# A new joint order of five engines' programs in a fused two-layer kernel

## The diff under test

The five programs are written as calls of small functions, one for each step, and these calls are put in another order up to the first block of the second product. The waits that stood between the calls move into the functions they belong to; operations, tiles and transfers are the same. From the second block of the second product on, only the spelling of the loops differs on PE, ACT and DVE, and a few transfers change places on SP. The core of the diff:

```diff
 SP
-q0 q1 ids q2 q3 x0 x1 beta gamma q5 q4 q6 q7 spill_o(8) A_fc spill_o(9) spill(0) x2 spill_o(10) ...
+load_ids()
+load_q(0)
+load_q(1)
+load_x(0)
+load_q(2)
+load_gb()
+load_q(3)
+load_q(5)
+load_x(1)
+spill_o(8)
+load_q(4)
+spill_o(9)
+spill(0)
+load_q(6)
+load_q(7)
+spill_o(10)
+load_x(2)
+spill(1)
+load_afc()
...
 GpSimd
-keep(0..7) load_tile(2) keep(8..15) load_tile(3) wout lb keep(16..39) add_beta(0) rstd1(0) ...
+keep(0..10) load_tile(2) keep(11..17) load_tile(3) keep(18..21) load_wout() keep(22..36)
+add_beta(0) keep(37) keep(38) rstd1(0) rstd2(0) rstd1(1) add_beta(1) rstd1(2) keep(39) clear_la()
...
 TensorE
-w_out 0 8 1 9 2 10 11, trans(0), w_out 12 3, maxima(0), trans(1), w_out 13 4 14, trans(2),
-w_out 5 15, fold_fc 0 1, w_out 6, fold_fc 2 3, trans(3), w_out(7), fold_fc 4..7, trans 4 5
+w_out 0 8 1 9, halves of 2 and 10 in turn, 11, trans(0), w_out 12 3 13, maxima(0), trans(1),
+halves of 4 and 14 in turn, w_out 5 15, fold_fc(0), trans(2), fold_fc(1), w_out 6, fold_fc 2 3,
+w_out(7), fold_fc 4..7, trans 3 4
-fold_fc(n), fc_group in turn for n = 8..31, trans 6 and 7 after n = 15 and 19
+the same steps with one or two folds or groups at a time, trans 5 6 after n = 15, trans 7 after n = 19
 ScalarE
-evac_u(n), y_cast(n - 2) in turn; e_evac(8) y_cast(38) y_cast(39) e_evac(9) z_square(0) z_cast(0) ...
+evac_u runs up to four ahead of y_cast; y_cast(36) e_evac(8) e_evac(9) y_cast(37) z_square(0) z_cast(0)
+y_cast(38) e_evac(10) z_square(1) y_cast(39) e_evac(11) ...
 VectorE (a maximum is half a slice; slice.half)
-scan 0..39 with maxima 0.0 0.1 1.0 1.1 2.0 2.1 3.0 3.1 5.0 5.1 after scans 13 16 19 21 24 26 31 33 36 38;
-ln(0), maxima 4, ln(1), maxima 6 7, amax_all(0), ln_stat1(2), ln_gamma(2), scales(0), ln_add(2) ...
+scan 0..38 with maxima 0.0 0.1 1.0 1.1 2.0 2.1 3.0 after scans 17 19 24 29 32 36 38;
+ln_stat1(0), maxima 3.1 5.0 5.1, ln_gamma(0), ln_add(0), ln_stat1(1), scan(39), maximum 4.0,
+ln_gamma(1), maximum 4.1, ln_add(1), ln_stat1(2), ln_gamma(2), maxima 6 7, ln_stat1(3),
+amax_all(0), ln_add(2), ln_gamma(3), scales(0), ln_add(3) ...
```

More of the change, by code:

```diff
@@ L281, in _, with load_sv, load_bout @@
             def _(q):
[L282 to L285, removed]
-                def load_q(n):
+                def load_sv():
+                    q.dma_start(out=sv[:], in_=cvec).then_inc(d_const, 16)
+                def load_bout():
+                    q.wait_ge(c_nh, 2)
+                    for p in (0, 32, 64):
+                        q.dma_start(out=lnr[0][p:p + 1, :], in_=bout).then_inc(d_bout, 16)
@@ L407, in _ @@
                 spill(5)
                 load_p(0)
+                load_x(7)
                 load_p(1)
+                load_p(2)
+                load_again(12)
+                for i in range(3, 6):
+                    load_p(i)
                 spill(6)
[L411 to L420, removed]
@@ L456, in _ @@
[L456 to L459, removed]
+                load_again(30)
+                load_again(31)
+                load_x(8)
+                load_a(2)
+                store(0)
+                load_gb2()
+                load_o(8)
+                load_a(3)
+                store(1)
+                load_a(4)
+                load_o(9)
+                load_x(9)
@@ L460, in _ @@
+                spill(8)
+                store(2)
+                load_x(10)
                 load_a(5)
-                store(2)
-                spill(8)
-                load_o(9)
                 store(3)
[L465 to L479, removed]
+                for i in range(3):
+                    spill(9 + i)
+                    load_o(10 + i)
+                    load_x(11 + i)
+                for i in range(4):
+                    store(4 + i)
+                    load_a(6 + i)
+                spill(12)
+                load_o(13)
+                load_x(14)
+                spill(13)
+                load_o(14)
@@ L480, in _ @@
+                load_x(15)
                 spill(14)
@@ L482, in _ @@
                 spill(15)
[L483 to L491, removed]
+                for i in range(6):
+                    store(8 + i)
+                    load_a(10 + i)
+                store(14)
+                store_last()
                 q.wait_ge(d_out[0], 16 * 7)
@@ L602, in zb @@
                     g.tensor_tensor(a[:], a[:], bpb[:], ALU.add).then_inc(e_a, 1)
-                g.wait_ge(d_gb, 32)
+                load_win(0)
+                load_tile(-1)
+                for i in range(1, 5):
+                    load_win(i)
+                load_tile(0)
+                load_tile(1)
+                split_bias()
+                for i in range(11):
+                    keep(i)
+                load_tile(2)
+                for i in range(11, 18):
+                    keep(i)
@@ L605, in _ @@
+                load_tile(3)
+                for i in range(18, 22):
+                    keep(i)
+                load_wout()
+                for i in range(22, 37):
+                    keep(i)
                 add_beta(0)
+                keep(37)
+                keep(38)
                 rstd1(0)
+                rstd2(0)
+                rstd1(1)
                 add_beta(1)
-                rstd2(0)
-                g.memset(la[:], 0.0).then_inc(c_la, 1)
-                rstd1(1)
+                rstd1(2)
@@ L633, in _ @@
+                rstd1(5)
+                rstd2(3)
+                rstd2(4)
+                rstd1(6)
+                add_beta(6)
+                rstd2(5)
+                rstd2(6)
+                add_beta(7)
+                rstd1(7)
+                rstd2(7)
+                load_lb(1)
+                zb(0)
+                zb(1)
+                rstd3(0)
+                rstd3(1)
+                zb(2)
                 add_beta(8)
+                rstd3(2)
+                zb(3)
                 rstd1(8)
+                rstd3(3)
@@ L649, in _ @@
                 add_beta(13)
-                for b in range(4, 7):
-                    rstd3(b)
-                    zb(b + 2)
+                for i in range(3):
+                    rstd3(4 + i)
+                    zb(6 + i)
                 rstd3(7)
@@ L805, in proj, with proj_three @@
                     mm.then_inc(r_full, 1)
+                def proj_three(m, h):
+                    t.wait_ge(h_free, 2 * m + h + 1)
+                    for b in range(3):
+                        if m == 0 and h == 0:
+                            r_wait(b)
+                        mm = proj_mm(b, h, m, m == 0, m == NFCH - 1)
+                        if m == NFCH - 1 and h == 1:
+                            mm.then_inc(r_full, 1)
                 def proj_last(b):
@@ new lines, in _ @@
+                for i in range(2):
+                    w_out_h(i, 0)
+                    w_out_h(i, 1)
+                    w_out_h(8 + i, 0)
+                    w_out_h(8 + i, 1)
+                w_out_h(2, 0)
+                w_out_h(10, 0)
+                w_out_h(2, 1)
+                w_out_h(10, 1)
+                w_out_h(11, 0)
+                w_out_h(11, 1)
+                trans(0)
+                w_out_h(12, 0)
+                w_out_h(12, 1)
+                w_out_h(3, 0)
+                w_out_h(3, 1)
@@ L833, in _ @@
+                w_out_h(5, 0)
+                w_out_h(5, 1)
+                w_out_h(15, 0)
+                w_out_h(15, 1)
+                fold_fc(0)
+                trans(2)
                 fold_fc(1)
-                w_out(6)
+                w_out_h(6, 0)
+                w_out_h(6, 1)
                 fold_fc(2)
                 fold_fc(3)
+                w_out_h(7, 0)
+                w_out_h(7, 1)
+                for i in range(4, 8):
+                    fold_fc(i)
                 trans(3)
-                w_out(7)
@@ new lines, in _ @@
+                fc_group(0, 0, 0)
+                fold_fc(9)
+                fold_fc(10)
+                fc_group(0, 0, 1)
+                fc_group(0, 0, 2)
+                fold_fc(11)
+                fc_group(0, 0, 3)
+                fold_fc(12)
+                fold_fc(13)
+                fc_group(0, 1, 0)
+                fc_group(0, 1, 1)
+                fold_fc(14)
+                fc_group(0, 1, 2)
+                fc_group(0, 1, 3)
+                fold_fc(15)
+                trans(5)
@@ new lines, in _ @@
+                trans(6)
+                fold_fc(16)
+                fc_group(0, 2, 0)
+                fold_fc(17)
+                fc_group(0, 2, 1)
+                fc_group(0, 2, 2)
+                fold_fc(18)
+                fold_fc(19)
+                fc_group(0, 2, 3)
+                trans(7)
+                fold_fc(20)
+                fc_group(0, 3, 0)
+                fold_fc(21)
+                fold_fc(22)
+                fc_group(0, 3, 1)
+                fc_group(0, 3, 2)
@@ new lines, in _ @@
+                fold_fc(23)
+                fc_group(0, 3, 3)
+                for i in range(4):
+                    fold_fc(24 + i)
```

(367 more changed lines are left out.)

507 lines of the change are left out of this document (229 added, 278 removed).

## The program it belongs to

```python
h = jnp.einsum('bsd,ed->bse', x, W_in) + b_in
s = s * decay + B_p * xt          # scan over the sequence; y = C_p * s
out = jnp.einsum('bse,fe->bsf', y, W_out) + b_out
x = layernorm(x + layernorm(out) * gamma + beta)
scale = jnp.max(jnp.abs(w)) / 127          # for W_fc and for W_proj
wq = jnp.clip(jnp.round(w / scale), -128, 127) * scale
h = gelu(x @ (Wq_fc + 2 * B_fc @ A_fc).T + b_fc)
h = h @ (Wq_proj + 2 * B_proj @ A_proj).T + b_proj
return layernorm(x + h)
```

## The kernel as it stood

| what | value |
|---|---|
| time, median of 3 runs | 677.62 us (676.71 to 678.34) |
| span of the profiled execution, slowest core | 673.3 us (other cores 668.7 to 672.4) |
| granted TensorE clock, mean of that core | 0.984 |
| PE busy in the span | 619.3 us (92%) |
| DVE busy | 342.2 us (51%) |
| ACT busy | 283.9 us (42%) |
| POOL busy | 184.2 us (27%) |
| PE busy, DVE busy in 100 to 120 us | 12.49 us, 12.34 us, granted clock 0.83 |
| PE busy, DVE busy in 120 to 140 us | 19.90 us, 19.23 us |
| PE busy in 140 to 200 us | 51.85 us of 60 |
| PE busy in 450 to 600 us | 149.26 us of 150 |
| transfers | 102.99 MB, mean 153 GB/s; 344 GB/s in 100 to 120 us |

### Profiler output for the unedited kernel

How to read it: one execution, slowest core, us unless ns; L and a number is a source line. 1 busy time by engine, 2 the same in 40 slices (tenths; PEclk the granted TensorE clock), 3 DMA queues, 4 the chain that set the end, 5 groups by cost and what they waited for, 6 DMA issues and landing times.

```text
span 673.3 us, 8814 instructions; the slowest of 8 cores (668.7 to 673.3 us)
## 1 busy us (share of the span) xinstructions
PE 619.3 (92%) x2857; PEld 280.5 (42%) x2914; DVE 342.2 (51%) x365; ACT 283.9 (42%) x353; POOL 184.2 (27%) x225
## 2 busy tenths in 40 slices
PE   1899896889887998999999999999999999999995
PEld 0344342434333443444444444444444444444442
DVE  0649976986699997787663212243412222000232
ACT  1356652457798848932066610026650004441000
POOL 5314332444221000223342373234410233000130
PEclk9989997989899999999999999999999999999998
DMA  8999999766666889776634301224200211000111
GB/s 112 173 254 298 223 270 336 273 228 199 210 249 196 335 253 279 256 168 210 210 127 134 117 32 62 94 94 157 94 32 32 89 68 63 1 0 1 63 62 63
DMA packets 20498, 102.99 MB, mean 153 GB/s; under 512 B 2659, under 2 KB 2787, under 8 KB 17510
## 3 DMA queue, kind: packets, MB, share of 16 engines
q1 hardware_dynamic: 18582, 91.94, 40.2%
q0 software_dynamic: 1872, 10.49, 9.6%
HBM read 91.93 MB, written 20.97 MB: 168 GB/s over the span
## 4 chain that ended last, share of the span: by engine, by line
PE 74%; DVE 8%; issue 6%; DMA 4%; ACT 3%; POOL 2%; another core or an unknown queue 1%; DVEq 0%; POOLq 0%; ACTq 0%
PE pO L793 31%; PE pF L772 29%; PE pF L683 4%; DMA xr<-xTt 4%; PE pF L750 2%; PE pF L707 2%; DVE samax L1088 2%; PE pF L793 2%; DVE srb L1081 2%; ACT ub L910 2%; DVE wfc L1140 1%; PE pO L707 1%; PE pO L741 1%; PE pF L721 1%
## 5 line engine op out<-in xcount | busy, mean ns | idle before, releaser
L772 PE MATMUL pF<-ybuf,wfc 128*128 128x512 bf16 x1002 | 226.1, 380 | 1.2
L793 PE MATMUL pO<-wpj,G 128*128 128x512 bf16 x942 | 217.4, 379 | 2.1 <-DVE lnr L1205 1.2
L975 ACT ACTIVATE G<-pF,sv,sscal 128x512 bf16<-128x512 f32 x128 | 99.2, 775 | 200.4 <-PE pF L772 197.3
L772 PEld LDWEIGHTS pF<-ybuf,wfc 128*128 128x128 bf16 x1024 | 100.2, 98 | 120.3 <-issue 1.7
L793 PEld LDWEIGHTS pO<-wpj,G 128*128 128x128 bf16 x960 | 93.8, 98 | 113.8 <-issue 1.6
L1205 DVE SCALAR_TENSOR_TENSOR lnr<-pO,sscal,lnr 128x1024 f32<-128x1024 f32 x13 | 16.7, 1283 | 180.1 <-PE pO L793 171.0
L683 PE MATMUL pF<-xr,win 128*128 128x512 bf16 x314 | 74.4, 396 | 20.1 <-DMA xr<-xTt 16.8
L683 PEld LDWEIGHTS pF<-xr,win 128*128 128x128 bf16 x320 | 31.6, 101 | 62.3 <-issue 29.4
L599 POOL TENSOR_SCALAR lnr<-lnr,rs,nb 128x1024 f32<-128x1024 f32 x14 | 16.7, 1192 | 103.5 <-DMA lnr<-aspill 64.7
L1081 DVE TENSOR_TENSOR_SCAN srb<-decay,carry,ub 128x512 f32<-128x512 f32 x32 | 40.0, 1275 | 7.8 <-ACT ub L910 4.9
L910 ACT ACTIVATE ub<-pF,cbb,cb 128x512 bf16<-128x512 f32 x40 | 30.8, 769 | 30.7 <-PE pF L683 30.7
(11 more groups left out here) (104 smaller groups left out, 522.5 us busy)
## 6 DMA issues: line engine op xcount, KB each, us to landing
rawp<-wpjP SPq DMA_DIRECT2D x9, 2048.0 KB, 10.9
rawq<-wfcQ SPq DMA_DIRECT2D x8, 2048.0 KB, 30.5
rre<-wpjP SPq DMA_DIRECT2D x16, 512.0 KB, 17.2
lnr<-xtok SPq DMA_DIRECT2D x14, 512.0 KB, 4.6
aspill<-lnr SPq DMA_DIRECT2D x14, 512.0 KB, 3.6
lnr<-aspill SPq DMA_DIRECT2D x14, 512.0 KB, 3.3
yout<-lnr SPq DMA_DIRECT2D x13, 512.0 KB, 2.6
xr<-xTt POOLq DMA_DIRECT2D x5, 1024.0 KB, 18.8
```

The source lines that it names most:

```text
L772: mm = t.matmul(fb(n), qdst(q)[:, k, 128 * m:128 * m + 128], ybuf[tt][:, k, :], start=(k == 0), stop=(k == NCH - 1))
L793: return t.matmul(pR(b)[:, 512 * h:512 * h + 512], G[:, gslot(m), 128 * (b % 4):128 * (b % 4) + 128], pdst(m)[:, 512 * h:512 * h + 512], s ...
L975: s.activation(G[:, p, :], fb(n), AF.Gelu, bias=col(C_BFC, m), scale=sscal[:, 1:2]).then_inc(f_free, 1)
```

## On the chip

The kernel now needs 0.91% more time.

The changed kernel took 683.66 us (median), against 677.57 us before on the same chip: a ratio of 1.0091, 95% interval 1.0064 to 1.0119. The forecast was 667.5 us, with a range that ended at 679 us. Some executions, here one of 699.28 us beside 682.30, 682.30 and 685.03 us, fall into a slower state in which the cores of one die show a lower clock; the times in this document are medians of all executions, the ratios are of the others alone.

What follows compares the result with a forecast made beforehand. TensorE sets the pace, held up by VectorE, up to the second product's first block. Up to 11.6 us gained, less about 1.5 us, gives 10 us: 677.6 - 10 = 667.6 us; predicted 667.5 us, between 658 and 679 us.

Steps and rivals of the forecast that it cites:

- the gain before the first product, counted at 11.6 us: TensorE, up to the first product: 5.3 us eviction stop, most of 4.6 us on normalisations and 1.7 us of clock go.
- so what is won there stays to the end: After the first block of the second product nothing is reordered, so the 10 us won before it lasts.
- The 10 us before the first product: Net gain: up to 11.6 us on TensorE, less about 1.5 us for later token tiles and moved fold waits.
- VectorE's 10.15 us wait for the sixth slice: VectorE's stall before the maximum at 106.52 us, on the first weight's sixth slice; expected to go.
- 5.3 us on an eviction: TensorE's stop at 111.35 us, waiting on ScalarE's eviction; expected to go with VectorE's stall.
- the root of the stop: TensorE's first stop comes from the sixth slice's late transfer; scans and evictions then need not wait for it.
- The rival named in the prediction: Slices five, seven, eight land late behind spills; first scale 4 us later than before, about 682 us; slower overall 0.17.
- 5.3 us of waits at the folds: TensorE's waits on VectorE at the weight folds, listed among its waits up to the second product's first block.

## Looking back

### Why the prediction was wrong

**Two steps failed: the gain before the first product, counted at 11.6 us, hardly came, and what was gained elsewhere was not kept.** The second decided that the kernel became slower. The forecast added up what TensorE would gain before the first product and said that nothing behind the first block of the second product is reordered, "so what is won there stays to the end". It never followed the second weight's transfers, whose order SP's program changes as well. Five 0.5 MB pieces of this weight, which are fetched a second time and needed only for its folds (the additions of the low-rank part), went in between and close behind the weight's eight 2 MB slices. The 0.5 MB low-rank factor that the folds use moved from 157 us to 234 us, behind them. The second weight's scale, its largest absolute value over 127, needs the last slice, and the first fold needs the factor.

**The main cause of the outcome is this order of loads for the second weight.** The last slice took 14.0 to 20.9 us from issue to landing over the cores, before 7.7 to 11.7 us. On the slowest core VectorE waited 6.98 us for it, and TensorE 7.2 us for the scale. The stretch from the last fold of the first weight to the first of the second, 17.0 us before, took 25.7 us there. With the five pieces put behind the slices and the factor put ahead of them again, and nothing else edited, the stretch was 17.6 or 17.7 us on every core and the time went from 1.0091 to 0.9970 of before. With only the pieces moved, the factor took the slice's place: VectorE waited up to 6.9 us for it, and the kernel took 1.0029 of before. The Trainium skill, *DMA: Bandwidth & Descriptors*, "Queues, rings and completion order", has it that on each DMA engine the descriptors of one queue are consumed in ring order. The traces agree: once the pieces stood behind the last slice, it landed within 7.7 to 11.2 us, and VectorE waited for it on no core.

**Why it cost so much here.** In the old kernel, with only the pieces and the factor put where the change puts them, the time was 1.0027 of before. The new order of the computing engines ended the folds of the first weight about 5 us earlier (235.0 against 239.8 us, mean of the cores) and so reached the second scale 5 us sooner. The gain was real, and it turned into a wait for transfers that had been put further back. Behind the wait came slow matmuls: eight took 3.26 us, against 1.89 us in the same place before (granted clock 0.87 from 238 to 264 us, before 1.00 from 242 to 260 us).

**The 10 us before the first product did not come.** That VectorE's 10.15 us wait for the sixth slice would go was right: it shrank to 0.56 us. But TensorE's stop only changed its cause, from 5.3 us on an eviction to 4.9 us on the first normalisation, which now sits behind four maxima; and the first scale came no earlier, with TensorE's transpose for it at 140.6 us against 139.7 us (means of the cores). The first product began at 179.5 us, before at 179.0 us, so in this execution the term of 11.6 us measured about zero. These means differ from one execution to the next: in three other kernels that are the same up to 150 us the transpose came at 137.0 to 137.9 us and the first product at 175.7 to 177.2 us, which makes the term 1.8 to 3.3 us. The transfer was not the root of the stop, as the forecast had it: with the last slices loaded ahead of the spills VectorE waited 0.4 us in all for the first weight, and the transpose still came at 140.1 us, without a wait, since TensorE waited ahead of it for a normalisation (3.7 to 5.6 us) and an eviction (1.6 to 4.2 us), and the new order puts one more output block, 3.9 us, ahead of it. A stop was counted as if taking one cause away took the stop away, though the same maxima, normalisations and evictions were still to be done.

**The rival named in the prediction was half right.** It feared that slices five, seven and eight of the first weight would land late behind spills that need the first normalisation, for about 682 us. The fifth stands only behind a spill of an evicted block and was not waited for. The other two did land late, for waits of 0.60 and 3.78 us on the slowest core, but with those loads put ahead of the spills the kernel still took 1.0056 of before and the first scale came no sooner. The time of 683.7 us came by another route.

**What was not foreseen** is where the gain came: the folds of the first weight, from the first product's start to the last fold, took 55 to 56 us against 60 to 62 us. The forecast had listed 5.3 us of waits at the folds and won none of them; in this stretch TensorE's waits for VectorE's folds fell from 2.4 to 4.5 us over the cores to 1.0 us or less. Where the rest came from was not tried.

**Behind the first block the order did change too,** on SP and on GpSimd. From the second weight's last fold to the end the changed kernel took 361.1 to 361.7 us, before 359.5 to 360.3 us; with SP's older order there, and GpSimd's new one kept, it took 359.5 us. With the pieces behind the slices, the factor ahead of them, and the loads of the spilled ninth block and of the second copy of gamma and beta ahead of the first store, the kernel took 0.9913 of before. Edits on SP's program alone thus turned the loss into a gain of 0.9%, with the new order of the other four engines left as it was.

**The time is that of the slowest core.** In the profiled executions the mean of the eight spans rose by 2.9 us (671.2 to 674.1 us), the largest by 7.5 us.

### What to carry to other kernels

When several programs are reordered together, follow each transfer to its first use over the whole program, not only through the stage that one expects to gain: here loads that were not urgent, ahead of one that was, made the difference between 1.0091 and 0.9970 of before. Removing a wait earlier on makes the next deadline come earlier, so check the transfers that feed it. Before counting a stop as won, ask what else stands ahead of it. Compare all cores: here a stretch that was the same on every core and then spread over 7 us pointed to a wait for a transfer.

### What the runs showed of the hardware

How long the same 2 MB load took to land depended on the loads ahead of it and on the core. The last slice of the second weight took 7.7 to 11.7 us over the eight cores before, 14.0 to 20.9 us in the changed kernel, and 7.7 to 11.2 us with the five pieces put behind it. In the changed kernel it took 14.0 us on core 4 and 20.9 us on core 3, and TensorE's wait for the scale was 0.3 us and 7.2 us, with the DMA engines busy 0.99 and 0.98 of the time from 225 to 262 us. Why those two cores differ stays open. Where no transfer was waited for, the stretch from the first weight's last fold to the second's first agreed within 0.1 us over the eight cores: 17.0 to 17.1 us before, and 17.6 to 17.7 us in both kernels with the pieces behind the slices and the factor ahead of them.
